# The sampling's multiply and first add of a half block as one VectorE operation each, in a deformable convolution with ZCA whitening

## What was changed

The four multiplies of 512 elements of a half block (2 patches x 256) become one of 2048, and the two first adds of 512 become one of 1024. The second add, the semaphores and the order of everything else stay.

```diff
-SHORT = 2
...
                 v4 = mine.rearrange("p t (k e) -> p (t k) e", e=CG)
-                for t in range(0, NH, SHORT):
-                    w4 = weight[:, bass.ds((((i * 2 + j) * 2 + h) * NH + t) * 4, SHORT * 4)]\
-                        .unsqueeze(2).to_broadcast([P, SHORT * 4, CG])
-                    part = v4[:, t * 4:(t + SHORT) * 4, :]
-                    times = eng.tensor_tensor(part, part, w4, ALU.mult)
+                w4 = weight[:, bass.ds(((i * 2 + j) * 2 + h) * (NH * 4), NH * 4)]\
+                    .unsqueeze(2).to_broadcast([P, NH * 4, CG])
+                times = eng.tensor_tensor(v4, v4, w4, ALU.mult)
                 times.then_inc(weighted, 1)
                 eng.wait_ge(weighted, half)
-                for t in range(0, NH, NH // 2):
-                    near = mine[:, t:t + NH // 2, :]
-                    total = eng.tensor_tensor(near[:, :, 0:ENT], near[:, :, 0:ENT],
-                                              near[:, :, ENT:PATCH], ALU.add)
+                total = eng.tensor_tensor(mine[:, :, 0:ENT], mine[:, :, 0:ENT], mine[:, :, ENT:PATCH],
+                                          ALU.add)
                 total.then_inc(halved, 1)
```

## What the kernel has to compute

```python
def _sample_one(img, grid):
    ...
    return g(x0, y0, w00) + g(x1, y0, w01) + g(x0, y1, w10) + g(x1, y1, w11)
...
sampled = _sample(v, grid) * mod[:, g_idx][:, :, None]
out = sampled.reshape(B, C, H, W)
return conv2d(out, out_w, out_b, 0)
```

## Baseline

| | us |
|---|---|
| median of 3 runs | 6324.82 (6318.48 to 6328.2) |
| the profiled execution, its own time | 6326.2 |
| its span | 6324.5 |
| VectorE (DVE) busy | 4533.9 (72%) |
| TensorE (PE) busy | 4330.4 (68%) |
| GpSimd (POOL) busy | 4063.7 (64%) |
| ScalarE (ACT) busy | 958.5 (15%) |
| chain that ended last: POOL, the gathers of L885 | 63% of the span |
| the same chain: issue | 21% |

### Its profile

One profiled execution on the slowest core, in us unless ns is written; L12 is line 12 of the kernel. 1 busy time (PEld: TensorE's weight loads), 2 busy tenths in 40 slices (PEclk: granted clock), 3 DMA queues, 4 the chain that ended last, 5 costly groups with the idle time before them and its releaser, 6 DMA issues.

```text
span 6324.5 us, 66880 instructions
## 1 busy us (share of the span) xinstructions
PE 4330.4 (68%) x16380; PEld 2676.7 (42%) x16380; DVE 4533.9 (72%) x10677; ACT 958.5 (15%) x2075; POOL 4063.7 (64%) x4115
## 2 busy tenths in 40 slices
PE   4766767777767767776777777767777444458776
PEld 2444444444444444444444444444444333344322
DVE  6777778777877787777877787777777545556554
ACT  1211111111111111111111111111111111100000
POOL 0077777777777777777777777777777777730000
PEclk9989888989898988888998889898888777669999
DMA  7977777777777777777877787777677544458999
GB/s 270 311 235 259 259 249 251 246 256 261 248 253 248 252 254 260 249 246 244 271 253 247 240 261 259 253 248 228 227 230 228 169 155 151 145 192 337 420 420 415
DMA packets 931607, 1612.83 MB, mean 255 GB/s; under 512 B 80944, under 2 KB 605872, under 8 KB 929456
## 3 DMA queue, kind: packets, MB, share of 16 engines
q0 software_dynamic: 196608, 537.13, 25.6%
q10 hardware_dynamic: 595968, 536.90, 25.1%
q1 hardware_dynamic: 138928, 537.74, 24.9%
HBM read 1074.58 MB, written 536.87 MB: 255 GB/s over the span
## 4 chain that ended last, share of the span: by engine, by line
POOL 63%; issue 21%; ACTq 7%; PE 3%; DMA 2%; DVE 2%; POOLq 0%; DVEq 0%; ACT 0%; SPq 0%
POOL patch L885 63%; ACTq L1266 7%; DMA xs_mem<-x_dram 1%; DMA v<-vring 1%; DMA out_dram<-patch 1%; DVE bst L434 0%; PE psO L1131 0%; DVE vring L501 0%; PE psA L1131 0%; PE psT L1131 0%; PE psA L986 0%; DMA patch<-x 0%; DVE taps L513 0%; POOLq L896 0%; PE psA L939 0%
## 5 line engine op out<-in xcount | busy, mean ns | idle before, releaser
L885 POOL DMA_INDIRECT patch<-v,index_now x4096 | 4057.8, 991 | 1534.4 <-issue 1534.4
L610 DVE TENSOR_TENSOR patch<-patch,weight 128x512 f32<-128x512 f32 x2048 | 1285.9, 690 | 1220.0 <-DMA patch<-v,index_now 1198.0
L986 PE MATMUL psA<-wB,xa_mem 128*128 128x364 f32 x3824 | 1584.3, 562 | 834.0 <-DVE taps L513 825.5
L986 PEld LDWEIGHTS psA<-wB,xa_mem 128*128 128x128 f32 x3824 | 815.6, 226 | 1463.0 <-DVE taps L513 1029.5
L1018 PE MATMUL psO<-sampT,wO_sb 128*128 128x512 f32 x2048 | 991.9, 630 | 0.0
L1046 PE MATMUL psG<-x1T 128*128 128x129 f32 x4096 | 590.6, 305 | 439.6 <-DVE gram L639 438.3
L1046 PEld LDWEIGHTS psG<-x1T 128*128 128x128 f32 x4096 | 552.2, 217 | 468.0 <-issue 272.0
L1150 ACT ACTIVATE vring<-vring 128x512 f32<-128x512 f32 x512 | 320.2, 625 | 2569.0 <-DVE vring L501 2569.0
L615 DVE TENSOR_TENSOR patch<-patch 128x512 f32<-128x512 f32 x1024 | 662.5, 688 | 17.7
L1032 PE MATMUL psT<-ident,xr_mem 128*128 128x128 f32 x2048 | 313.2, 303 | 398.0 <-DVE xr_mem L630 397.2
L1018 PEld LDWEIGHTS psO<-sampT,wO_sb 128*128 128x128 f32 x2048 | 400.0, 206 | 411.5 <-issue 411.5
(11 more groups left out here) (209 smaller groups left out, 2678.4 us busy)
## 6 DMA issues: line engine op xcount, KB each, us to landing
v<-vring ACTq DMA_DIRECT2D x128, 2048.0 KB, 13.4
xa_mem<-x_dram SPq DMA_DIRECT2D x128, 1024.0 KB, 9.3
xr_mem<-x_dram SPq DMA_DIRECT2D x128, 1024.0 KB, 6.2
x<-xr_mem ACTq DMA_DIRECT2D x128, 1024.0 KB, 4.6
xs_mem<-x_dram SPq DMA_DIRECT2D x112, 1024.0 KB, 6.6
patch<-v,index_now POOLq DMA_INDIRECT x4096, 3.0
patch<-x SPq DMA_DIRECT2D x64, 1024.0 KB, 12.5
out_dram<-patch ACTq DMA_DIRECT2D x64, 1024.0 KB, 32.7
```

What stands on the lines that cost most here:

```text
L610: times = eng.tensor_tensor(part, part, w4, ALU.mult)
L885: eng.indirect_dma_start(out=patch[n][:, t, :], out_offset=None, in_=v2_flat[k], in_offset=bass.IndirectOffsetOnAxis(ap=index_now[n][:, t: ...
L986: mm = eng.matmul(conv_bank[wide][r][:, 0:NA], xa[m][j][:, c, r * W:(r + 1) * W], wB[:, c, :], start=(c == 0), stop=(c == CC - 1))
```

## Timing with the edit

The kernel now needs 9.0% more time.

| | before | after |
|---|---|---|
| median, us | 6321.79 (8 runs, 6317.02 to 6328.2) | 6889.44 (8 runs, 6876.28 to 6902.9) |
| the profiled execution, its own time | 6326.2 | 6882.35 |
| its span | 6324.5 | 6880.6 |
| VectorE busy | 4533.9 | 4390.2 |
| GpSimd busy | 4063.7 | 4624.1 |

The ratio is 1.0899, with a 95% interval of 1.0887 to 1.0911: 568 us slower, with less work on VectorE.

What follows compares the result with a forecast made beforehand. The prediction took GpSimd's chain of gathers as the bound: 1.1 to 1.2 us more hold for each of 512 half blocks, 6325 + 575 = 6900 us, 8 times in 10 between 6680 and 7040.

Steps and rivals of the forecast that it cites:

- GpSimd sets the pace: Where the change acts: 4096 gathers back to back, mean 991 ns, 0.30 us of issue between; VectorE waits 1198 us for them.
- The saving forecast: VectorE's multiplies and first adds: 0.3 us less for each of 512 half blocks, all in VectorE's idle time.
- one multiply of 2048 elements takes 2.3 us and one add of 1024 1.2 us: VectorE's merged operations: about 2.3 us instead of 2.49 for four multiplies, 1.2 instead of 1.29 for two adds.
- a gather waits for the end of the running operation: Gathers beside VectorE: held early on until the running operation ends; one multiply of 2048 removes three openings.
- two gathers in the multiply: Timeline before: gathers starting 0.65 and 0.23 us into a multiply group took 1.47 and 1.28 us, stretched 0.52 and 0.33.
- the multiply would hold a gather for 1.5 us: Multiply of 2048: one gather starts on average 0.6 us in, held 1.7 less 0.2 us; before, about 0.3 us.
- the add of 1024 holds little more: Merged first add: hardly any further hold on the gathers; no separate size given.
- The reason given: At the first add: the released gather ends 0.9 us after the multiply, and the next starts as the add ends.
- The net of 1.1 to 1.2 us for each half block: GpSimd's chain: added hold per half block, times 512, 560 to 610 us in all.
- something inside a long operation might let the gathers through: Gathers in the multiply: hold broken within it, gathers keep 991 ns, about 6320 us; within 0.2% was given 0.09.

## Afterwards

### Why the prediction was right

The main cause of the measured outcome is this: a gather that begins while VectorE multiplies with both inputs in SBUF is held until the multiply ends, and the gathers, back to back on GpSimd, are the path that sets the time. Gathers that begin in the multiply took 1.06 us on average before and 2.26 us after, where an undisturbed one takes 0.945 us; the gathers' busy time grew by 560 us and the span by 556 us. With the long multiply replaced by a sum of the same length (2285 ns) that has one input in SBUF and leaves the weights out, 788 gathers began inside it at 0.945 us on average and the kernel took 6333 us, not 6889.

- That GpSimd sets the pace and VectorE's savings are worth nothing: right. VectorE saved 147 us of busy time and waited 702 us more for the patches, and the idle time between gathers stayed at 1531 us. The saving forecast was 0.3 us for each half block (154 us), and 0.29 us was measured.
- That one multiply of 2048 elements takes 2.3 us and one add of 1024 1.2 us: 2294 and 1225 ns.
- That a gather waits for the end of the running operation and slips through where the next begins: right. Held gathers end 0.81 to 0.83 us after the multiply or the add that held them, whether that took 0.69, 1.22 or 2.29 us. The forecast read this from two gathers in the multiply, and did not say which operations hold. Those with both inputs in SBUF do. The residual (one input in PSUM, 744 ns) held none of the 286 gathers that began in it, the statistics (one input, 680 ns) none of 158. As the multiply has two, this gap cost the forecast nothing.
- That the multiply would hold a gather for 1.5 us in each half block, and had held 0.3 us before: both somewhat high. After, the gathers that began in it were 676 us longer than 0.945 us each, over 480 half blocks (eight gathers each): 1.41 us for each. Before, it was 118 us over some 483: 0.24 us. The errors lie on the same side and nearly cancel, 1.16 us against 1.2; that part is luck.
- That the add of 1024 holds little more: it held less, 5 us extra in all where the two short ones had 20. The second add's 16 us, of which the forecast said nothing, went too. The reason given was right: the gather released by the multiply fixes the next one's start, which falls at the add's end. With the long multiply and two short adds the kernel took 6933 us, some 40 us more than with both changed.
- The net of 1.1 to 1.2 us for each half block: 560 / 512 = 1.09, just under it. The forecast of 6900 us stands against 6889.
- That something inside a long operation might let the gathers through, with 6320 us: did not happen. The longest gather went from 1.48 to 3.07 us.

The loss does not grow in proportion to the length. With the multiply in operations of 512, 1024 and 2048 elements and the adds as before, the kernel took 6326, 6355 and 6933 us. Gathers begin 1.25 us apart. Two operations of 1.2 us mostly hold one gather and leave an opening where the next one comes. One of 2.3 us covers more than a whole interval, so at least one gather begins in it. In 474 of 480 long multiplies just one began where it is held, and the holds ran up to 2.1 us. That the interval is what makes the step is argued from these three points and the timelines; the interval itself was not varied.

### What to carry to other kernels

Where GpSimd's indirect DMAs set the time, the length of each VectorE operation with two inputs in SBUF is a price paid on GpSimd, though VectorE has idle time. Here the price was already being paid before the change: all gathers together were 187 us over 0.945 us each, which is the most that removing every hold could give back. Keep such operations shorter than the interval between gathers, or give them one input in SBUF, before saving VectorE's fixed costs. Read the gathers' minimum, median and maximum and look up in the timeline what VectorE ran when the longest began: here a median that stood still under a moving tail was a hold, and GpSimd's busy time counted it as work.

### What the runs showed of the hardware that was not expected

- A VectorE operation with two inputs in SBUF does hold up an indirect DMA issued by GpSimd: up to 2.1 us for one gather (3.07 against 0.945 us). The Trainium skill, "SBUF — State Buffer", section "Who interferes with whom", tells of a probe in which `tensor_tensor` did not stall DMAs, and infers that making descriptors needs the write side only. For the indirect DMA the measurement differs: had `tensor_tensor` not stalled it, the kernel would have stayed near 6320 us by this case's times. The same section's rule on GpSimd instructions that read SBUF fits, if the hold is on the gather's reading of its indices, which lie there; no run here separates what the gather reads from what it writes.
- The gather can be held only near its start. With the long multiply, one that began at 3039.28 us, 0.40 us ahead of it, took 0.94 us, most of it beside the multiply. When the two begin together it is VectorE that waits: 24 gathers began between 0.02 us before the start of a long multiply and 0.05 us after it. 20 of them passed at 0.95 us and their multiplies took 2.30 to 2.37 us in the place of 2.29; the other four were held to the multiply's end. The sum with one input, met in the same way by 23 gathers, never took more than 2.29 us.
- Gathers and holds fall into step. Estimates with random phases gave 6450 us for two multiplies of 1024 and at least 6380 us for the add alone; measured were 6355 and 6351 us. A released gather ends 0.82 us after the operation that held it, so the next one, 0.30 us later, starts some 1.12 us after it.
- TensorE's mean granted clock fell from 0.875 to 0.835, and its matmuls of the first convolution went from 562 to 589 ns on average, in the changed kernel, in which it idled more between them (985 us ahead of that line, where it was 834). With GpSimd setting the pace this cost nothing that shows: the gathers' growth of 560 us accounts for the span's 556.
